# Setup of a 32-tile fused kernel: loads regrouped, the position network interleaved with the weight splits, half of an expert split given to ScalarE

## The edit

All of the change lies in what runs before iteration 2. The loads that attention a's preparation waits for no longer include the bias table, the output weights `A.wo` and `A.g_out`; these have semaphores of their own, waited for at their first use, and `A.wo` is issued later. The second input tile is issued in the middle of the weights, where SyncE waits until tile 0 has been normalized (the buffer is the same). VectorE's `setup_bc` interleaves the steps of the position network with the splits and with the preparation of attention c. ScalarE makes the high halves of the experts' weights, and VectorE makes each low half behind it. The functions `high` and `low` are the two loops of the former `split`; `setup_decay` is the former second part of `setup_b`.

```diff
@@ -523,9 +525,7 @@
                     for n in range(1 + b):
-                        load(sp, ld_a, A.bias[part, n:H:1 + b, :], table[:, b - n:H:1 + b, :])
-                load(sp, ld_a, A.wo[:, :, :], ins["L0_cond_Wo"].rearrange("(k p) n -> p k n", p=P))
-                load(sp, ld_a, A.g_out[:, :], rows(ins["L0_cond_g_out"]))
+                        load(sp, ld_bias, A.bias[part, n:H:1 + b, :], table[:, b - n:H:1 + b, :])
@@ -536,6 +536,9 @@
                 load(sp, ld_b, w_bc_staged[:, :, NST:], ins["L0_attn_C_proj_w"].rearrange("(k p) n -> p k n", p=P))
+                load_x(1, ahead=True)
+                load(sp, ld_wo, A.wo[:, :, :], ins["L0_cond_Wo"].rearrange("(k p) n -> p k n", p=P))
+                load(sp, ld_wo, A.g_out[:, :], rows(ins["L0_cond_g_out"]))
                 load(sp, ld_b, w_out[:, :, :], ins["L0_attn_out_proj_w"].rearrange("(k p) n -> p k n", p=P))
@@ -567,7 +570,8 @@
             def load_experts():
-                sp.wait_ge(split_b, 2)
+                sp.wait_ge(split_in, 3)
+                sp.wait_ge(split_abc, 2)
                 for k in range(KD):
@@ -586,8 +590,8 @@
-            def load_x(t):
-                if isinstance(t, int) and t == 0:
+            def load_x(t, ahead=False):
+                if t == 0 or (t == 1 and not ahead):
                     return
@@ -734,6 +738,8 @@
                     pe.wait_ge(*act.at("O11", t))
+                    if s == "a" and t == 0:
+                        pe.wait_ge(ld_wo, n_ld[ld_wo.name])
                     for hp in range(HP):
@@ -890,10 +896,11 @@
                 bank = mlp_bank
-                pe.wait_ge(prep_nk, 1)
-                pe.matmul(bank[0][:, 0:1], const("halves"), nk_sq[:, :], start=True, stop=True)\
-                  .then_inc(prep_nk_pe, 1)
                 for layer in range(2):
+                    if layer == 1:
+                        pe.wait_ge(prep_nk, 1)
+                        pe.matmul(bank[0][:, 0:1], const("halves"), nk_sq[:, :], start=True, stop=True)\
+                          .then_inc(prep_nk_pe, 1)
                     pe.wait_ge(*mlp_dve.at(f"s{layer}", 0))
@@ -910,7 +917,10 @@
                 pe.wait_ge(prep_c, 1)
-                pe.wait_ge(split_c, 2)
+                pe.wait_ge(split_in, 3)
+                pe.wait_ge(split_abc, 2)
+                pe.wait_ge(split_e, KD * NE // 2)
+                pe.wait_ge(split_c, 3)
                 pe.wait_ge(b_e_split, 2)
@@ -1144,6 +1154,28 @@
                 act.activation(lam_e[:, :], a_base[:, :], ACT.Exp, scale=-1.0).then_inc(prep_lam, 1)
+                def rstd_of_layer(layer):
+                    act.wait_ge(*mlp_dve.at(f"mv{layer}", 0))
+                    act.activation(C.rstd_l[:, :], C.mv[:, 1:2], ACT.Ln, bias=eps5[:, :])\
+                       .then_inc(mlp_act.done(f"rl{layer}"), 1)
+                    act.wait_ge(*mlp_act.at(f"rl{layer}", 0))
+                    act.activation(C.rstd[:, :], C.rstd_l[:, :], ACT.Exp, scale=-0.5)\
+                       .then_inc(mlp_act.done(f"r{layer}"), 1)
+                def sigmoid_of_layer(layer, v):
+                    act.wait_ge(*mlp_dve.at(f"v{layer}", 0))
+                    act.activation(mh[3], v, ACT.Exp, scale=-1.0).then_inc(mlp_act.done(f"e{layer}"), 1)
+                    act.wait_ge(*mlp_dve.at(f"e{layer}", 0))
+                    act.activation(mh[3], mh[3], ACT.Ln).then_inc(mlp_act.done(f"l{layer}"), 1)
+                    act.wait_ge(*mlp_act.at(f"l{layer}", 0))
+                    act.activation(mh[3], mh[3], ACT.Exp, scale=-1.0).then_inc(mlp_act.done(f"s{layer}"), 1)
+                rstd_of_layer(0)
+                sigmoid_of_layer(0, mh[1])
+                rstd_of_layer(1)
+                sigmoid_of_layer(1, mh[4])
                 act.wait_ge(prep_lam_g, 1)
@@ -1153,25 +1185,17 @@
+                act.wait_ge(ld_c, n_ld[ld_c.name])
+                act.wait_ge(ld_e, n_ld[ld_e.name])
+                for n in range(NE // 2):
+                    for k in range(KD):
+                        act.activation(w_e[0][:, k, 2 * n:2 * n + 2, :], w_e_staged[k][n], ACT.Copy,
+                                       scale=g_out_col[:, k:k + 1]).then_inc(split_e, 1)
                 act.wait_ge(prep_nk, 2)
                 act.activation(nk_l[:, :], nk_ss[:, :], ACT.Ln, scale=L2_SCALE).then_inc(prep_nk_act, 1)
                 act.wait_ge(prep_nk_act, 1)
                 act.activation(nk_r[:, :], nk_l[:, :], ACT.Exp, scale=-0.5).then_inc(prep_nk_act, 1)
-
-                for layer in range(2):
...
                 act.wait_ge(cd_zeroed, 1)
@@ -1245,6 +1269,8 @@
                         if s == "a":
+                            if t == 0:
+                                dve.wait_ge(A.bias_folded, 2)
                             dve.tensor_tensor(X.prob[:, heads, :], src, X.bias[:, heads, :], ALU.add)\
@@ -1299,6 +1325,8 @@
                         dve.wait_ge(*d.at("cn", t))
+                        if t == 0:
+                            dve.wait_ge(ld_wo, n_ld[ld_wo.name])
                         dve.tensor_tensor(X.c[:, :], X.cn[:, :], X.g_out[:, :], ALU.mult).then_inc(d.done("c"), 1)
@@ -1510,72 +1537,98 @@
                    .then_inc(prep_b, 1)
...
+                dve.wait_ge(prep_b, 1)
+            def setup_bc():
                 d, bank = mlp_dve, mlp_bank
...
+                def stats_of(layer):
                     dve.wait_ge(*d.at(f"h{layer}", 0))
                     dve.bn_stats(C.st[:, :], mh[0]).then_inc(d.done(f"st{layer}"), 1)
                     dve.wait_ge(*d.at(f"st{layer}", 0))
                     dve.bn_aggr(C.mv[:, :], C.st[:, :]).then_inc(d.done(f"mv{layer}"), 1)
+                def norm(layer, nrm, gain):
                     dve.wait_ge(*mlp_act.at(f"r{layer}", 0))
                     dve.tensor_scalar(nrm, mh[0], C.mv[:, 0:1], C.rstd[:, :], ALU.subtract, ALU.mult)\
                        .then_inc(d.done(f"n{layer}"), 1)
                     dve.wait_ge(*d.at(f"n{layer}", 0))
                     dve.tensor_tensor(nrm, nrm, gain, ALU.mult).then_inc(d.done(f"v{layer}"), 1)
+                def guard(layer):
                     dve.wait_ge(*mlp_act.at(f"e{layer}", 0))
                     dve.tensor_scalar(mh[3], mh[3], GUARD, 1.0, ALU.min, ALU.add).then_inc(d.done(f"e{layer}"), 1)
+                def gated(layer, nrm, res):
                     dve.wait_ge(*mlp_act.at(f"s{layer}", 0))
                     dve.tensor_tensor(res, nrm, mh[3], ALU.mult).then_inc(d.done(f"s{layer}"), 1)
+                def turned(layer):
                     dve.wait_ge(*mlp_pe.at(f"T{layer}", 0))
                     dve.tensor_copy(mhT, bank[1][:, 0:D].rearrange("p (k n) -> p k n", k=KD))\
                        .then_inc(d.done(f"T{layer}"), 1)
...
+                dve.wait_ge(ld_mlp, n_ld[ld_mlp.name])
+                dve.scalar_tensor_tensor(mh[0], m_w0, const("distance"), m_b0, ALU.mult, ALU.add)\
+                   .then_inc(d.done("h0"), 1)
+                stats_of(0)
+                dve.wait_ge(ld_b, n_ld[ld_b.name])
+                high(in_chunks, split_in)
+                norm(0, mh[1], m_g0)
+                high(abc_chunks, split_abc)
+                guard(0)
+                dve.wait_ge(split_in, 1)
+                low(in_chunks[0:2], split_in)
+                gated(0, mh[1], mh[2])
+                low(in_chunks[2:4], split_in)
+                turned(0)
+                dve.wait_ge(split_abc, 1)
+                low(abc_chunks, split_abc)
+                dve.wait_ge(*mlp_pe.at("h1", 0))
+                dve.tensor_tensor(mh[0], bank[2][:, 0:D], m_b1, ALU.add).then_inc(d.done("h1"), 1)
+                stats_of(1)
+                setup_decay()
+                norm(1, mh[4], m_g1)
+                dve.wait_ge(ld_c, n_ld[ld_c.name])
+                dve.tensor_tensor(nk_sq[:, :], nk_col[:, :], nk_col[:, :], ALU.mult).then_inc(prep_nk, 1)
+                guard(1)
+                setup_weights(C, prep_c, 1.0)
+                gated(1, mh[4], mh[5])
+                dve.memset(CD[:, :, :], 0.0).then_inc(cd_zeroed, 1)
+                dve.tensor_copy(b_e_parts[:, :], b_e[:, :]).then_inc(b_e_split, 1)
+                turned(1)
+                high(gate_chunks, split_c)
+                dve.wait_ge(b_e_split, 1)
+                rows = slice(LVW, LVW + NE)
+                dve.tensor_tensor(b_e_parts[rows, :], b_e[rows, :], b_e_parts[rows, :].bitcast(F32), ALU.subtract)\
+                   .then_inc(b_e_split, 1)
                 dve.wait_ge(*mlp_pe.at("pos", 0))
                 dve.tensor_tensor(m_pos, bank[2][:, 0:H], m_b2, ALU.add).then_inc(d.done("pos"), 1)
+                dve.wait_ge(prep_nk_pe, 1)
+                dve.tensor_scalar(nk_ss[:, :], bank[0][:, 0:1], 1.0e-24, None, ALU.max).then_inc(prep_nk, 1)
+                dve.tensor_scalar(kq[:, :], q_scale[:, :], k_scale[:, :], 8.0 * L2_SCALE, ALU.mult, ALU.mult)\
+                   .then_inc(prep_nk, 1)
                 dve.wait_ge(*mlp_pe.at("posT", 0))
```

(52 more changed lines are left out.)

## What the kernel has to compute

```python
x = x + scan_block(attention_a(x))     # "a": 16 heads, table bias, null key; "b": gated state scan
x = x + experts(attention_c(x))        # "c": 16 heads, normalized q and k, bias from a position network

def rel_pos_bias(n, w0, b0, g0, w1, b1, g1, w2, b2, dtype):
    pos = jnp.arange(-n + 1, n, dtype=dtype)[:, None]
    h = jax.nn.silu(ln(pos @ w0 + b0, g0))
    h = jax.nn.silu(ln(h @ w1 + b1, g1))
    h = h @ w2 + b2
    ...
def _L0_ffn_ref(x, gate_w, gate_b, expert_w, expert_b):
    ...
    sel = jnp.argmax(gates, axis=-1)                        # one of 8 experts of 256 x 256
    y_all = jnp.einsum('td,edh->eth', xt, expert_w) + expert_b[:, None, :]
    out = jnp.einsum('te,eth->th', onehot, y_all)
```

## Baseline

| what | value |
|---|---|
| time, median of 3 runs | 1702.59 us (1700.55 to 1709.38) |
| profiled execution | 1701.75 us, span 1700.0 us |
| mean granted TensorE clock | 0.964 of full speed |
| busy share of PE, DVE, ACT, POOL | 90%, 67%, 60%, 52% |
| PE busy tenths, slices 1 to 7 (42.5 us each) | 1, 4, 4, 7, 8, 9, 9 |
| DMA rate in 10 to 20, 20 to 30 and 30 to 40 us | 270, 263 and 263 GB/s |
| DVE idle between 77.14 us and 93.27 us (position network), summed from the waits in its timeline | 9.7 us |
| PE busy in 50 to 110 us | 20.6 us of 60 |

### Profiler output for the unedited kernel

One profiled execution on the slowest core, in us unless ns is written; L12 is line 12 of the kernel. 1 busy time (PEld: TensorE's weight loads), 2 busy tenths in 40 slices (PEclk: granted clock), 3 DMA queues, 4 the chain that ended last, 5 costly groups with the idle time before them and its releaser, 6 DMA issues.

```text
span 1700.0 us, 33584 instructions
## 1 busy us (share of the span) xinstructions
PE 1536.8 (90%) x11855; PEld 1215.1 (71%) x11855; DVE 1144.8 (67%) x2632; ACT 1027.5 (60%) x2423; POOL 878.0 (52%) x552
## 2 busy tenths in 40 slices
PE   1447899999999999999999999999999999999875
PEld 1335677787777777787787777787777777777653
DVE  2554677677777777776777777767677677766443
ACT  0225667666666666766666667766666666676431
POOL 1114565555555566555555566555555556655431
PEclk9658999999999999999999999999999999999986
DMA  8120000000000000000000000000000000000000
GB/s 232 53 32 1 8 11 11 8 11 11 11 11 11 4 11 11 8 11 11 11 11 11 4 11 11 11 8 11 11 11 11 8 7 11 11 5 8 8 4 7
DMA packets 40362, 27.98 MB, mean 16 GB/s; under 512 B 19826, under 2 KB 38402, under 8 KB 40196
## 3 DMA queue, kind: packets, MB, share of 16 engines
q1 hardware_dynamic: 40196, 25.83, 5.8%
HBM read 21.10 MB, written 4.71 MB: 15 GB/s over the span
## 4 chain that ended last, share of the span: by engine, by line
PE 77%; DVE 6%; ACT 6%; issue 5%; POOL 2%; POOLq 0%; DVEq 0%; SPq 0%; DMA 0%; ACTq 0%
PE bank L676 13%; PE bank L738 13%; PE bank L704 7%; PE bank L630 7%; PE bank L632 7%; PE bank L631 7%; PE bank L839 3%; DVE u L1378 2%; PE bank L717 2%; PE bank L660 2%; ACT c_qT L990 2%; PE bank L807 2%; PE bank L644 1%; PE bank L832 1%; PE bank L655 1%
## 5 line engine op out<-in xcount | busy, mean ns | idle before, releaser
L1645 POOL TENSOR_TENSOR y<-y,u 128x512 f32<-128x512 f32 x128 | 165.4, 1292 | 57.2 <-DVE u L1378 35.5
L1637 POOL TENSOR_TENSOR u<-xe,Ef 128x512 f32<-128x512 f32 x96 | 128.2, 1350 | 94.3 <-ACT Ef L1106 94.2
L1630 POOL TENSOR_TENSOR y<-xe,d_row 128x512 f32<-128x512 f32 x32 | 40.7, 1273 | 241.7 <-DVE xe L1325 185.5
L1106 ACT ACTIVATE Ef<-bank 64x512 f32<-64x512 f32 x256 | 150.8, 589 | 4.8
L1606 POOL TENSOR_TENSOR a_prob<-a_prob,a_mask 128x1024 f32<-128x1024 f32 x32 | 75.6, 2363 | 139.3 <-DVE a_prob L1248 139.3
L676 PEld LDWEIGHTS bank<-a_xnT,a_wq 128*128 128x128 f32 x1024 | 123.9, 194 | 15.4 <-ACT Ef L1106 12.9
L676 PE MATMUL bank<-a_xnT,a_wq 128*128 128x128 f32 x1024 | 130.1, 281 | 1.7 <-ACT Ef L1106 1.7
L1597 POOL TENSOR_TENSOR c_prob<-c_prob,c_bias 128x1024 f32<-128x1024 f32 x32 | 75.8, 2369 | 102.0 <-DVE c_prob L1252 102.0
L924 ACT ACTIVATE c_rstd_l<-c_mv,eps 128x1 f32<-128x1 f32 x64 | 18.9, 295 | 177.7 <-DVE c_mv L1188 177.7
L738 PE MATMUL bank<-c_wo,c_prob 128*128 128x256 f32 x512 | 121.1, 391 | 4.9 <-ACT c_prob L1000 4.8
L676 PE MATMUL bank<-c_xnT,c_wq 128*128 128x128 f32 x1024 | 124.5, 280 | 0.0
(11 more groups left out here) (289 smaller groups left out, 4365.3 us busy)
## 6 DMA issues: line engine op xcount, KB each, us to landing
a_xin<-in_x SPq DMA_DIRECT2D x32, 128.0 KB, 2.8
xres<-in_x SPq DMA_DIRECT2D x32, 128.0 KB, 2.6
out<-acc SPq DMA_DIRECT2D x32, 128.0 KB, 1.7
a_wq<-in_L_cond_Wq SPq DMA_DIRECT2D x1, 1024.0 KB, 5.9
a_wo<-in_L_cond_Wo SPq DMA_DIRECT2D x1, 1024.0 KB, 6.7
c_wq<-in_L_cond_Wq SPq DMA_DIRECT2D x1, 1024.0 KB
c_wo<-in_L_cond_Wout SPq DMA_DIRECT2D x1, 1024.0 KB
u<-in_L_ffn_expert_w SPq DMA_DIRECT2D x3, 256.0 KB, 4.5
```

The source lines that it names most:

```text
L1106: act.activation(Ef[l][seq, :], src, ACT.Exp, scale=-1.0).then_inc(a.done(f"E{l}{b}"), 1)
L1637: pool.tensor_tensor(u[l][:, :], xi[:, :], (E0u if l == 0 else Ef[l])[:, :], ALU.mult)\
L1645: pool.tensor_tensor(y[:, :], y[:, :], tm[l][:, :], ALU.add).then_inc(g.done(f"y{l}"), 1)
```

## Measured

Run time went down by 1.5%.

| | before | after |
|---|---|---|
| time, median of 6 runs each | 1702.74 us (1696.62 to 1709.38) | 1676.84 us (1672.47 to 1685.56) |
| ratio | | 0.9848, 95% interval 0.9813 to 0.9883 |
| span of the profiled execution | 1700.0 us | 1673.5 us |
| store of tile 0 issued | 247.81 us | 225.20 us |
| from there to the end of the span | 1452.2 us | 1448.3 us |

The change takes 25.9 us (1.5%) off the median; by the interval it is 20 to 32 us. The profiled executions differ by 26.5 us, of which 22.6 us are there when tile 0 is stored. Tile 19 is 22.4 us sooner (1151.19 and 1128.80 us), so the steady part has the same length in both. Among the executions of the kernel before that the experiments are compared with, one took 2222.09 us at a mean granted clock of 0.649 and is left out of the ratios.

The account below looks back on a forecast made before the run. VectorE's setup and its loads were taken to bound the first 104 us, with TensorE nearly idle. Loads 14 us plus setup_bc 3.5 us made 17.5 us, so 1702.6 becomes 1685 us, between 1678 and 1694.

Parts of the forecast that it names:

- the way in which the change could turn out slower: Second tile queues behind weights in DMA engines, lands near 40 us; waits and late expert loads cost 5 us net: 1706 us.
- the first term: Loads ahead of setup_bc on VectorE: earlier preparation and second tile start setup_bc near 45 us instead of 59.23, worth 14 us.
- Start of the preparation: VectorE's first preparation, at 19.49 us before, should start 6 us sooner without the bias table and output weights in its loads.
- Tile 0 normalized: End of VectorE's normalization of tile 0: near 21.5 us instead of 28.1, after which the second tile can be issued.
- From there to the first scores: ScalarE's copy of q for tile 0 moves from 34.88 to about 28.5 us; scores start there instead of behind 42.3.
- The step that the second tile would no longer bind: Ahead of the first scores: second tile lands near 25 us instead of 42.3, so ScalarE's copy of q binds instead.
- The second term: Within setup_bc, 44.7 us before: filling idle time and moving high halves off VectorE, less new waits, is worth 3.5 us.
- 5 us of high halves: Early in setup_bc: high halves lasting 5 us run on VectorE ahead of its wait for ScalarE, free 9.6 us after the start.
- the idle time to be filled: In setup_bc, the position network's 9.7 us of VectorE idle time is filled with splits.
- every microsecond taken out there should shift the whole pipeline: VectorE's setup and loads in the first 104 us: each microsecond saved moves all 32 tiles forward, since nothing behind is touched.

## Review

### Why the prediction was right and where it missed

The main cause of the measured outcome is that the second input tile is loaded in the middle of the weights and no longer behind them. VectorE used to stand still for 14.22 us for it, with everything behind. With this load alone put back behind the weights, the preparation of the weights for the scan, attention c and the experts (setup_bc) starts on VectorE at 59.80 us instead of 38.97, tile 0 is stored 20.7 us later, and the kernel takes as long as before (1.0026 of it, interval 1.0 to 1.0051). What held the tile back was its place in SyncE's row of loads. These are SyncE's issues of it, before and then after:

```profile
38.13 0.36 SPq L593 DMA_DIRECT2D a_xin<-in_x  x1
```

```profile
17.26 0.34 SPq L597 DMA_DIRECT2D a_xin<-in_x  x1
```

In the kernel after it is issued as soon as tile 0 is normalized (17.24 us), and VectorE uses it at 21.98 us. So it did not queue behind the weights in the DMA engines until some 40 us, which had been named as the way in which the change could turn out slower.

**The forecast of 1685 us, 17.5 us faster, had the mechanism and the direction; 1676.84 us, 25.9 us faster, lies 1.2 us below its range of 1678 to 1694.** The step that failed is the first term, the stretch in front of setup_bc, sized at 14 us. It measured 20.3 us (59.23 to 38.97). Four parts make up the 6.3 us, once 0.2 us of rounding (13.8 us had been taken as 14) is taken off. With them the gain is 24.0 us at the end of setup_bc where 17.5 had been forecast, and that is most of the miss.

- *Start of the preparation, forecast 6 us sooner.* It was 7.3 us sooner (19.49 to 12.21): 1.3 us.
- *Tile 0 normalized, forecast near 21.5 us.* It was at 17.24 us, so another 3.0 us. I had carried the length of attention a's preparation over nearly unchanged. But a pair of its operations had taken 2.06 us and a single one 2.33 us only because GpSimd folded the bias table beside them. In the kernel after, the table lands later than VectorE starts, and the preparation is through at 15.26 us, when the fold has just begun (15.19 us). With the table put back into the first wait it took 6.82 us again, and 3.08 us with only the fold moved behind it. That the two missed each other is partly luck: in the kernel that makes the experts' high halves on VectorE, and is the same up to there, the preparation began 0.8 us later (12.97 us), one pair met the fold and took 2.13 us, tile 0 was normalized at 20.09 us, and setup_bc began at 41.78 us.
- *From there to the first scores.* The scores are TensorE's products of q and K. Their gain was counted from 42.3 us, where VectorE got the second tile, but before they began only at 43.71 us: 1.4 us more. Most of that is lost again, since the products of the first half of q took 3.78 us instead of 3.20, and the scores began 0.7 us behind the start of ScalarE's copy of it and not together with it. They began at 25.32 us instead of the forecast 28.5, and what is left for this part is 0.3 us.
- *From the scores to setup_bc, where no gain was forecast.* It became 1.9 us shorter, 13.65 us instead of 15.52, because TensorE no longer stood idle in front of it. The rows below show it.

TensorE's timeline before, around the first scores of tile 0 (L704) and the second half of q (L676):

```profile
43.71 1.98 PE L704 MATMUL bank<-a_K,a_qT 128*64 128x128 f32 x16 [8.87 <-DVE a_K L1217]
45.61 3.05 PE L676 MATMUL bank<-a_xnT,a_wq 128*128 128x128 f32 x16
```

The same after:

```profile
25.32 1.09 PE L708 MATMUL bank<-a_K,a_qT 128*64 128x128 f32 x16 [0.77 <-ACT a_qT L970]
26.34 2.05 PE L680 MATMUL bank<-a_xnT,a_wq 128*128 128x128 f32 x16
```

And the windows of each, before and then after (the granted clock stands behind the engines' busy times, ahead of the DMA share):

```profile
43.00:46.00 3.00, 2.29 (x18) 1.99 (x19) 1.25 (x5) 0.50 (x2) 0.00 (x0) 0.50 0.01 1
```

```profile
25.00:27.00 2.00, 1.68 (x21) 1.54 (x22) 0.55 (x1) 0.57 (x3) 0.00 (x0) 1.00 1.12 272
```

Behind 8.87 us of idle time TensorE worked at 0.50, its lower level of 1.2 GHz; behind 0.77 us it worked at the upper one of 2.4 GHz, and the same products took 1.09 and 2.05 us instead of 1.98 and 3.05. The Trainium skill, "TensorE: Matmul & The Clock Gate", section "Part 1: The HAM clock gate (the "warmup" mystery)", says that the clock follows how busy the array has been; these rows agree.

The step that the second tile would no longer bind was right: the scores begin 0.14 us after ScalarE's copy of q ends (25.18 us), and VectorE had K before that (23.26 us).

**The second term, 3.5 us from setup_bc, was right in size.** setup_bc took 41.04 instead of 44.75 us. Most steps in it came as forecast: ScalarE was free 9.6 us after its start, TensorE's transposes came 17.4 us after it (56.35 us), the expert loads were issued after 21.0 us (59.96 us) and needed 8.9 us until ScalarE used them (68.91 us). One was misread: 5 us of high halves were to fill VectorE's time until ScalarE is free, but only those of the input projection stand ahead of that wait (39.96 to 42.59 us), and VectorE stood 6.66 us. And the idle time to be filled, given as 9.7 us, adds up to 9.4 us by the waits in the timeline before. That the sum came out within 0.2 us is so in part luck. What I had not asked is whether the high halves were worth moving at all: with VectorE making them setup_bc took 40.05 us, since VectorE had been waiting 3.83 us for ScalarE anyway.

**The step "every microsecond taken out there should shift the whole pipeline" held only to within some 3 us.** The gain of 24.0 us at the end of setup_bc was 22.6 us at tile 0's store. The kernel with the changed loads alone ended setup_bc 2.6 us later than the kernel after, and stored tile 0 at 224.93 us against 225.20. With the interleaving and ScalarE's halves alone it was the other way: setup_bc ended 5.1 us sooner than before, and tile 0 was stored 7.0 us sooner. The windows from 50 to 60 us behind the end of setup_bc show where the first two differ, first after, then with the loads alone:

```profile
130.01:140.01 10.00, 8.99 (x44) 7.15 (x41) 4.53 (x8) 3.60 (x8) 4.36 (x4) 0.61 0.00 0
```

```profile
132.64:142.64 10.00, 7.58 (x44) 6.33 (x44) 5.08 (x12) 4.37 (x11) 5.01 (x4) 1.00 0.00 0
```

44 matmul records keep TensorE busy for 8.99 us at a clock of 0.61 and for 7.58 us at 1.00. All eight kernels, these two and the variants, issue the same work behind setup_bc, and they fall into two groups. Where the clock of these 10 us was 0.94 to 1.00, tile 0 was stored 141.9 to 142.3 us behind the end of setup_bc; where it was 0.61 to 0.68, 143.8 to 145.2 us. The kernels before and after are both in the second group. Five of the eight have the same VectorE setup_bc, and two of these are in the first group and three in the second, so the 3 us go with the clock and not with the change. What turns the clock to one or the other is not shown. A gain of 3.7 us in setup_bc is of the same size as this difference, so whether it reached the end is not shown either: with the interleaving and ScalarE's halves alone the time was 0.9983 of before, interval 0.9953 to 1.0014.

### What to carry to other kernels

Look in the prologue for the engine's longest wait, and ask where in the one row of loads its transfer stands, not how large it is: 128 KB moved forward was worth 20 us beside a light first group, and the 1.6 MB taken out of the first wait were worth nothing while that small load stood last. The two work together: with the small load moved forward, putting only the bias table back into the first wait let setup_bc begin 5.9 us later. When a wait is shortened, do not carry over the durations behind it: an operation that met another engine's work, or a TensorE at its lower clock, can get its own length back. And before work is given to an engine because it is idle, look which of the first engine's own waits stands behind it there: moving the high halves to ScalarE saved VectorE 3.2 us and cost it a wait of 3.83 us.

### What the runs showed of the hardware

The last tiles take a time of their own. These are the windows from the store of tile 29 to the end of the span, of the kernel before, after, and with the loads alone:

```profile
1629.50:1700.00 70.50, 43.93 (x231) 33.65 (x229) 23.82 (x61) 12.16 (x33) 11.76 (x7) 0.78 0.02 6
```

```profile
1606.75:1673.50 66.75, 40.20 (x231) 30.26 (x229) 23.84 (x61) 12.19 (x33) 11.97 (x7) 0.85 0.02 7
```

```profile
1610.26:1685.20 74.94, 48.48 (x232) 37.37 (x231) 23.84 (x61) 12.19 (x33) 11.96 (x7) 0.73 0.02 6
```

The work is the same (231 or 232 matmul records, 23.8 us of VectorE), and it takes 66.75 us at a mean granted clock of 0.85 and 74.94 us at 0.73. TensorE is busy for 60 to 65% of this stretch, and its clock is on the lower level for part of it. Of the 26.5 us between the two profiled executions of before and after, 3.75 us fall here, where the change altered nothing. The median says 25.9 us and tile 0's store 22.6 us; the interval of 20 to 32 us holds both. Whether an earlier start makes a slow or a fast end more likely can't be settled from one trace of each kernel.
